# A transformer block with a Taylor-type layer and a ternary feed-forward layer on eight cores: float16 halves of x before the transposes, gate products ahead of up products, bit matrices in column pieces, and a split last part

## Chip, cores and metric

One Trainium2 chip, all 8 cores, one launch. Each core takes 256 of the 2048 tokens and the whole of the weights; no core talks to another. The metric is the device time of the slowest core in microseconds (us). A core has TensorE (PE, with its weight loads PEld), VectorE (DVE), ScalarE (ACT), GpSimd (POOL), SyncE (SP, which issues the loads) and 16 DMA engines.

## What is computed

With x of 2048 tokens by H = 512 and xn = layernorm(x), the output is x + attn(xn) + ffn(xn).

```
attn(xn):  u = xn @ up_w.T ; d = xn @ gate_w.T - point           # 128 columns each
           t0 = u ; t_m = t_(m-1) * d / m   (m = 1..6; from m = 5 only where |d| <= 2.5)
           sum over m of t_m @ W_m.T                             # 7 float matrices, 128 x 512
         + (silu(xn @ g.T) * (xn @ p.T)) @ down.T                # width 1248
ffn(xn):   xq = clip(round(xn * sqrt7 / (mean|xn| + eps)), -8, 7) per token
           w_q = clip(round(w / (mean|w| + eps)), -1, 1)         # for w_gate, w_up, w_down, width 1376
           prod = (xq @ up_q.T) * relu(xq @ gate_q.T)**2         # scaled by the means
           q8 = clip(round(prod * 127 / (max|prod| + eps)), -128, 127) per token
           q8 @ down_q.T * scales
```

The weights are float32 in memory, and their means, ternary values and float16 halves are made on the chip.

## The kernel before

**Float products in halves.** Each float32 operand is split into a float16 high half (ACT) and a float16 low half (DVE: value minus high half), and a product is three float16 products: high by high, and twice high by low. Weights are scaled by WS = 64 on the way.

**Tiles.** Two token tiles t of 128. The matrices multiplied from xn come in 11 pairs p: pair 1 is "s" (up_w and gate_w of attn), the others are 128 columns each of g and p of the float feed-forward layer (the last 96). `up(p)` is 24 matmuls of 256 tokens into one of four PSUM banks. `silu` (ACT) and `f_prod` (DVE) make h of a pair, `h_hi` and `h_lo` its halves; `term` (DVE) makes t_m, `t_hi` and `t_lo` its halves. `down(u)`, u = 0 to 16 (7 terms, 10 tiles of h), is 6 matmuls of 512 columns, three per token tile, summed over all u in two banks `acc`. Weight pairs are loaded into a ring of four raw buffers (L357) and split (`w_hi` L448, `w_lo` L586) into a ring of three; the down matrices likewise in groups DG (`d_hi` L454, `d_lo` L591).

**Head.** `stats`, `xc` (x less mean), `rstd` per token tile on DVE with a root on ACT; `rstd` also makes a diagonal of 1/std (L554). `xt(t)` transposes and scales in one step, as four float32 products of xc by that diagonal; `x_hi` and `x_lo` split the result in PSUM. `quant` makes xq, `xqt` transposes it. PE first runs 15 and then 4 and 2 matmuls on zeros.

**Ternary matrices.** Gate and up come in four pieces of 128 rows, w_down in five of up to three chunks of 128 rows. `bit_sum` (ACT, L462) sums absolute values per partition, POOL sums over partitions (`bit_total`, L409), `bit_means` (DVE) makes mean and scale, `round` (DVE L612 or ACT L467, by a list) and `clip` (DVE L618) make the values. The raw down matrix uses the buffer of the raw gate matrix, so SP waits for its rounds before it loads. `bp(n)`, n = 0 to 5 (token tile, third of the columns), multiplies gate and up by xqT into a pair of banks; it waits for the clips of both matrices. ACT then makes relu and square in one of two buffers, DVE the product (`b_prod` L666) and its maximum (`b_max` L673), then `b_scale`, `q8` (round, L696) and `q8c` (clip) for the whole token tile. q8 of tile 0 is transposed by two DMAs (L393), that of tile 1 on PE with copies on ACT (L504) and DVE. `bd(n)` (L837) multiplies by the down matrix, for tile 0 in 512 columns, for tile 1 in two halves of 256; it waits for all clips of the down matrix. `add_float` (L714) and `add_bit` (L722) end a part, which SP stores (L396).

**Order.** There is no scheduler on the chip: each engine runs its own written list (`LOADS`, `PE_ORDER`, `ACT_ORDER`, `DVE_ORDER`) strictly in order, and semaphores order the engines against each other. The end of the lists before:

```
PE_ORDER:  ... ('bp', 5), ('down', 14), ('down', 15), ('bd', 0), ('down', 16), ('q8t', 1, 0), ('q8t', 1, 1), ('bd', 1), ('bd', 2)
DVE_ORDER: ... ('b_scale', 0), ('d_lo', 8), ('h_lo', 5), ('q8', 0), ('bit_means', 2), ('b_prod', 3), ('q8c', 0), ('round', 2, 2), ('b_max', 3),
    ('clip', 2, 0), ('round', 2, 3), ('b_prod', 4), ('clip', 2, 1), ('b_max', 4), ('clip', 2, 2), ('round', 2, 4), ('clip', 2, 3),
    ('b_prod', 5), ('clip', 2, 4), ('b_max', 5), ('d_lo', 9), ('b_scale', 1), ('q8', 1), ('out_scale', 0), ('q8c', 1), ...
ROUND_ACT = [(1, 0), (1, 1), (2, 0), (2, 1)]      # rounds of matrix 1 (up) and 2 (down) that ACT makes
```

## Time and profile before

| | us |
|---|---|
| median of 2 runs | 94.92 (94.71 to 95.13) |
| the profiled execution | 95.62 |
| its slowest core, core 4, first to last instruction | 93.5 |
| its other cores | 88.5 to 91.2 |

The profile is of core 4 of that execution. The time holds what lies around the span too. A share of busy time is of the span; idle time of an engine counts only where it is on the path to the end. Times in rows are from the start of the span.

### The profile page before, as it was taken

What the parts mean: (1) busy time and instruction counts of PE and PEld (TensorE: products, weight loads), DVE (VectorE), ACT (ScalarE), POOL (GpSimd) and SP (SyncE); (2) the same over time, 40 slices, a digit from 0 to 9 for tenths busy, and PEclk for the clock granted to TensorE, in tenths of its full rate; (3) what the DMA queues carried; (4) which work ended last, traced back from release to release, by engine and by line L of the source; (5) the groups of instructions that cost most, each with busy time, mean ns of one, the idle gap of its engine ahead of it and who ended that gap; (6) DMA issues with size and microseconds to landing.
All of it is one profiled execution on the core that took longest, in us unless ns stands there. A gap on an engine that the chain in (4) does not pass through costs nothing.

```text
span 93.5 us, 1422 instructions; the slowest of 8 cores (88.5 to 93.5 us)
## 1 busy us (share of the span) xinstructions
PE 77.9 (83%) x501; PEld 49.3 (53%) x503; DVE 73.8 (79%) x165; ACT 63.0 (67%) x100; POOL 3.8 (4%) x8
## 2 busy tenths in 40 slices
PE   3993989999999999996991499999999970199780
PEld 1332767888868868874490244444344520034560
DVE  2079979999889595999678998579957899995940
ACT  5118599535799978947999993989749999100300
POOL 0000006200000001000002000000000100000000
PEclk9999999999999999999999999999999999958999
DMA  0989998999999999999993599999800007000032
GB/s 2 266 193 314 314 284 239 269 224 280 302 309 351 298 346 322 298 346 351 352 304 146 140 320 389 273 289 374 266 29 2 0 16 138 0 0 7 4 121 99
DMA packets 8598, 20.05 MB, mean 214 GB/s; under 512 B 2128, under 2 KB 2512, under 8 KB 8592
## 3 DMA queue, kind: packets, MB, share of 16 engines
q1 hardware_dynamic: 8448, 19.70, 68.7%
q10 hardware_dynamic: 144, 0.26, 0.9%
q8 instruction: 4, 0.07, 0.3%
q14 instruction: 2, 0.02, 0.1%
HBM read 19.08 MB, written 0.52 MB: 210 GB/s over the span
## 4 chain that ended last, share of the span: by engine, by line
issue 27%; DMA 25%; DVE 21%; PE 12%; ACT 9%; SPq 1%; POOLq 1%; POOL 1%; ACTq 0%
DMA w_bit_raw_up<-in_w_bu 12%; DMA w_down_raw<-in_w_all 8%; PE bank L837 7%; DMA xin<-in_x 5%; ACT w_bit L462 5%; DVE up_rings L586 4%; PE bank L749 2%; DVE w_bit_down L618 2%; DVE w_bit_down L612 2%; DVE st L532 1%; PE bank L796 1%; DVE w_down_split L591 1%; DVE prod_max_of_chunk L673 1%; DVE up_rings L666 1%; ACT w_down_split L454 1%
## 5 line engine op out<-in xcount | busy, mean ns | idle before, releaser
L780 PE MATMUL bank<-xT_split,up_rings 128*128 128x256 f16 (+1 forms) x264 | 30.3, 273 | 0.3 <-ACT xT_split L419 0.2
L780 PEld LDWEIGHTS bank<-xT_split,up_rings 128*128 128x128 f16 (+1 forms) x264 | 25.8, 100 | 4.8 <-ACT xT_split L419 0.7
L448 ACT ACTIVATE up_rings<-up_rings 128x1024 f16<-128x1024 f32 (+2 forms) x12 | 11.5, 962 | 3.9 <-DMA up_rings<-in_w_all 2.7
L796 PE MATMUL bank<-w_down_split,h_split 128*128 128x512 f16 (+1 forms) x60 | 13.9, 379 | 0.0
L591 DVE SCALAR_TENSOR_TENSOR w_down_split<-w_down_raw,w_down_split 128x1024 f16<-128x1024 f32 (+2 forms) x10 | 10.6, 1061 | 3.4 <-ACT w_down_split L454 3.4
L796 PE MATMUL bank<-w_down_split,term_split 128*128 128x512 f16 x42 | 9.9, 379 | 3.9 <-DVE w_down_split L591 3.9
L586 DVE SCALAR_TENSOR_TENSOR up_rings<-up_rings 128x1024 f16<-128x1024 f32 (+2 forms) x12 | 13.0, 1106 | 0.0
L454 ACT ACTIVATE w_down_split<-w_down_raw 128x1024 f16<-128x1024 f32 (+2 forms) x10 | 9.3, 926 | 3.8 <-DMA w_down_raw<-in_w_down 2.0
L837 PE MATMUL bank<-w_bit_down,up_rings 128*128 128x256 bf16 (+3 forms) x33 | 6.8, 369 | 5.6 <-DVE w_bit_down L618 5.0
L815 PE MATMUL bank<-w_bit,xqT 128*128 128x512 bf16 (+1 forms) x46 | 9.8, 356 | 0.1
L796 PEld LDWEIGHTS bank<-w_down_split,h_split 128*128 128x128 f16 (+1 forms) x60 | 5.9, 98 | 6.8
L844 PE MATMUL bank<-zeros 128*128 128x512 f16 x21 | 7.4, 517 | 1.5 <-DVE zeros L737 1.5
L796 PEld LDWEIGHTS bank<-w_down_split,term_split 128*128 128x128 f16 x42 | 4.0, 98 | 8.3 <-DVE w_down_split L591 4.4
L837 PEld LDWEIGHTS bank<-w_bit_down,up_rings 128*128 128x128 bf16 (+1 forms) x33 | 3.5, 110 | 8.8 <-DVE w_bit_down L618 5.5
L815 PEld LDWEIGHTS bank<-w_bit,xqT 128*128 128x128 bf16 x48 | 4.5, 98 | 5.1 <-DVE up_rings L666 0.7
L462 ACT ACTIVATE w_bit_down<-w_bit_raw_gate_down 128x1536 bf16<-128x1536 f32 (+2 forms) x5 | 5.7, 1132 | 1.8 <-DMA w_bit_raw_gate_down<-in_w_bd 1.8
L462 ACT ACTIVATE w_bit<-w_bit_raw_gate_down 128x1376 bf16<-128x1376 f32 x4 | 5.4, 1343 | 0.8 <-DMA w_bit_raw_gate_down<-in_w_bg 0.8
L504 ACT COPY up_rings<-bank 128x768 bf16<-128x768 bf16 x1 | 0.8, 798 | 7.5 <-PE bank L824 7.5
L462 ACT ACTIVATE w_bit<-w_bit_raw_up 128x1376 bf16<-128x1376 f32 x4 | 5.4, 1355 | 0.6 <-DMA w_bit_raw_up<-in_w_bu 0.6
L844 PEld LDWEIGHTS bank<-zeros 128*128 128x128 f16 x21 | 2.6, 127 | 5.1 <-issue 3.2
L652 DVE SCALAR_TENSOR_TENSOR h<-bank,silu_out 128x256 f32<-128x256 f32 (+1 forms) x10 | 4.2, 419 | 1.3 <-ACT silu_out L479 1.3
L666 DVE TENSOR_TENSOR up_rings<-bank,up_rings 128x512 f32<-128x512 f32 (+1 forms) x6 | 3.8, 632 | 1.3 <-ACT up_rings L499 1.2
(85 smaller groups left out, 93.6 us busy)
## 6 DMA issues: line engine op xcount, KB each, us to landing
up_rings<-in_w_all SPq DMA_DIRECT2D x9, 512.0 KB, 7.3
w_bit_raw_gate_down<-in_w_bg SPq DMA_DIRECT2D x4, 688.0 KB, 9.1
w_bit_raw_up<-in_w_bu SPq DMA_DIRECT2D x4, 688.0 KB, 13.1
w_down_raw<-in_w_down SPq DMA_DIRECT2D x4, 512.0 KB, 8.4
w_down_raw<-in_w_all SPq DMA_DIRECT2D x3, 512.0 KB, 10.5
w_bit_raw_gate_down<-in_w_bd SPq DMA_DIRECT2D x2, 768.0 KB, 8.9
w_bit_raw_gate_down<-in_w_bd SPq DMA_DIRECT2D x2, 512.0 KB, 13.2
up_rings<-in_w_all SPq DMA_DIRECT2D x2, 256.0 KB, 6.0
```

The lines of the kernel that those rows point to most:

```text
L448: nc.scalar.mul(split_pair(p, 0)[:, cols], raw_pair(p)[:, cols], WS).then_inc(w_hi, 1)
L454: nc.scalar.mul(split_group(g, 0), raw_group(g), WS).then_inc(d_hi, 1)
L462: nc.scalar.activation(dst, raw, ACT.Abs, accum_out=wabs[0:rows, n:n + 1]).then_inc(bit_abs, 1)
L586: nc.vector.scalar_tensor_tensor(split_pair(p, 1)[:, cols], raw_pair(p)[:, cols], WS, split_pair(p, 0)[:, cols], ALU.mult, ALU.subtract).t ...
L591: nc.vector.scalar_tensor_tensor(split_group(g, 1), raw_group(g), WS, split_group(g, 0), ALU.mult, ALU.subtract).then_inc(d_lo, 1)
L652: nc.vector.scalar_tensor_tensor(h32[0:rows, j, :], up_bank(p, 1)[0:rows, TOK:2 * TOK], 1.0 / WS, silu_out[0:rows, j % S_RING, :], ALU.mul ...
L666: nc.vector.tensor_tensor(prod[:, t, o:o + cols], pair_banks(n)[1][:, 0:cols], relu[:, n % 2, 0:cols], ALU.mult).then_inc(pair_used, 1)
L780: ins = nc.tensor.matmul(to, up_weights(p, wp, side, k), xT[:, xp, k, :], start=(k == 0 and wp == xp), stop=(k == KC - 1 and xp == 1))
L796: ins = nc.tensor.matmul(acc[t][:, :], a, down_weights(u, wp), start=(u == 0 and ap == wp), stop=(u == ND - 1 and ap == 1))
L815: ins = nc.tensor.matmul(pair_banks(n)[side][:, 0:cols], xqT[:, k, P * t:P * (t + 1)], WB[:, side, I * k + o:I * k + o + cols], start=(k = ...
L837: ins = nc.tensor.matmul(OUT_BANKS[n][:, lo:hi], q8T[0:rows, t, c, :], WBD[0:rows, H * c + lo:H * c + hi], start=(c == 0), stop=(c == NI - 1))
L844: nc.tensor.matmul(bank[7][:, :], zeros[:, 0:64].bitcast(F16), zeros[:, 0:256].bitcast(F16), start=True, stop=True)
```

## The change

- x: `n_hi` (ACT) and `n_lo` (DVE) make the float16 halves of the scaled, centred x before the transposes. PE transposes each half (`xt(t, part)`, float16), and after the first runs 11 `filler` matmuls on zeros. `x_hi` and `x_lo` copy out of PSUM in halves. `rstd` makes no diagonal. The constants come by ACT's queue, x of tile 1 by SP's. There are 12 warm-up matmuls and none between transposes.
- Pairs 0 and 1 are multiplied per token tile (`upt(p, t)`).
- Gate products (`bg`) come ahead of up products (`bu`); relu and square are kept for all columns (`gate2`, in the raw gate buffer), and `b_prod` reads them there. `prod` and `q8T` lie in the raw up buffer. The raw down matrix has a buffer of its own.
- The gate matrix comes in pieces of 512, 512 and 352 columns, the up matrix in six of 256 (the last 96), w_down in six pieces; each has semaphores of its own, so a product waits only for its columns. All weights lie in one stream in memory, in the order of `LOADS`, each block contiguous.
- q8 is rounded and clipped in two parts per tile (rounded on ACT but for one) and always transposed by DMA. `b_pre` is the part of `b_scale` that needs no maximum.
- The last three down units run part by part: 512 columns of tile 0, 384 of tile 1, then, after the bit product, the other 128 of tile 1 into a bank of their own, added by `add_rest`. `bd(t, k)` goes by pieces of the down matrix, 512 columns wide for both tiles.
- h is in seven batches, h32 in a ring of four; all four orders are new.

```diff
-DOWN_CHUNKS = [(0, 3), (3, 6), (6, 8), (8, 10), (10, 11)]
-ROUND_ACT = [(1, 0), (1, 1), (2, 0), (2, 1)]
+DOWN_CHUNKS = [(0, 2), (2, 4), (4, 6), (6, 8), (8, 10), (10, 11)]
 Q8T_PARTS = [(0, 6), (6, 11)]
-OUT_PARTS = [(0, 0, 512), (1, 0, 256), (1, 256, 512)]
-Q8T_SP = [(0, 0), (0, 1)]
+OUT_PARTS = [(0, 0, 512), (1, 0, 384), (1, 384, 512)]
+SPLIT_UNITS = 2
+GATE_COLS = [(0, 512), (512, 512), (1024, 352)]
+UP_COLS = [(0, 256), (256, 256), (512, 256), (768, 256), (1024, 256), (1280, 96)]
+FILLERS = 11
...
+    ('x', 0), ('x', 1), ('w', 0, 0), ('w', 0, 1), ('w', 1), ('w', 2), ('d', 0), ('w', 3), ('d', 1), ('w', 4),
+    ('w', 5), ('bit', 0, 0), ('w', 6), ('bit', 0, 1), ('w', 7), ('bit', 0, 2), ('w', 8), ('w', 9), ('d', 2),
+    ('bit', 1, 0), ('bit', 1, 1), ('bit', 1, 2), ('bit', 1, 3), ('bit', 1, 4), ('bit', 1, 5), ('w', 10), ('d', 3),
+    ('d', 4), ('d', 5), ('d', 6), ('bit', 2, 0), ('bit', 2, 1), ('bit', 2, 2), ('bit', 2, 3), ('bit', 2, 4),
+    ('bit', 2, 5), ('d', 7), ('d', 8), ('d', 9), ('q8t', 0, 0), ('q8t', 0, 1), ('q8t', 1, 0), ('q8t', 1, 1),
+    ('store', 0), ('store', 1), ('store', 2),
...
+ACT_ORDER = [
+    ('idh',), ('root', 0), ('x_abs', 0), ('n_hi', 0), ('root', 1), ('x_hi', 0, 0), ('w_hi', 0, 0), ('x_hi', 0, 1),
+    ('w_hi', 0, 1), ('n_hi', 1), ('w_hi', 1), ('tables',), ('x_hi', 1, 0), ('x_abs', 1), ('x_hi', 1, 1), ('w_hi', 2),
+    ('d_hi', 0), ('w_hi', 3), ('silu', 0), ('d_hi', 1), ('w_hi', 4), ('h_hi', 0), ('t_hi', 0), ('silu', 1),
+    ('xqT_copy', 0), ('xqT_copy', 1), ('t_hi', 1), ('w_hi', 5), ('silu', 2), ('t_hi', 2), ('bit_sum', 0, 0),
...
+    ('d_hi', 3), ('sq', 0), ('relu', 3), ('d_hi', 4), ('round', 1, 2), ('round', 1, 5), ('d_hi', 5), ('round', 1, 1),
+    ('relu', 4), ('silu', 9), ('relu', 5), ('sq', 1), ('bit_sum', 2, 0), ('sq', 2), ('sq', 3), ('sq', 4),
+    ('bit_sum', 2, 1), ('bit_sum', 2, 2), ('sq', 5), ('h_hi', 6), ('d_hi', 6), ('bit_sum', 2, 3), ('bit_sum', 2, 4),
+    ('d_hi', 7), ('bit_sum', 2, 5), ('q8', 0, 0), ('d_hi', 8), ('q8', 0, 1), ('d_hi', 9), ('q8', 1, 0),
+    ('round', 2, 2), ('round', 2, 1), ('round', 2, 3), ('round', 2, 5),
...
+    ('stats', 0), ('xc', 0), ('rstd', 0), ('stats', 1), ('xc', 1), ('rstd', 1), ('n_lo', 0), ('w_lo', 0, 0),
+    ('x_lo', 0, 0), ('x_lo', 0, 1), ('w_lo', 0, 1), ('n_lo', 1), ('w_lo', 1), ('expos',), ('x_lo', 1, 0),
+    ('x_lo', 1, 1), ('quant', 0), ('quant', 1), ('w_lo', 2), ('t_zero',), ('f_prod', 0), ('w_lo', 3), ('delta',),
+    ('term', 1), ('d_lo', 0), ('term', 2), ('w_lo', 4), ('term', 3), ('term', 4), ('t_lo', 0), ('term', 5),
...
+    ('round', 1, 0), ('b_pre', 0), ('clip', 1, 4), ('d_lo', 4), ('clip', 1, 0), ('clip', 1, 5), ('clip', 1, 2),
+    ('b_pre', 1), ('clip', 1, 1), ('d_lo', 5), ('f_prod', 9), ('b_prod', 0), ('b_prod', 1), ('b_max', 0),
+    ('b_max', 1), ('b_prod', 2), ('b_prod', 3), ('b_max', 2), ('b_prod', 4), ('b_scale', 0), ('b_max', 3),
+    ('b_max', 4), ('b_prod', 5), ('d_lo', 6), ('b_max', 5), ('h_lo', 6), ('b_scale', 1), ('d_lo', 7), ('q8', 1, 1),
+    ('d_lo', 8), ('q8c', 0, 0), ('q8c', 0, 1), ('bit_means', 2), ('d_lo', 9), ('q8c', 1, 0), ('round', 2, 0),
+    ('clip', 2, 2), ('q8c', 1, 1), ('clip', 2, 0), ('clip', 2, 1), ('round', 2, 4), ('clip', 2, 3), ('clip', 2, 4),
+    ('out_scale', 0), ('out_scale', 1), ('clip', 2, 5), ('add_float', 0), ('add_float', 1), ('add_bit', 0),
+    ('add_bit', 1), ('add_rest',),
...
+    ('xt', 0, 0), ('xt', 0, 1), ('upt', 0, 0), ('xt', 1, 0), ('xt', 1, 1), ('upt', 1, 0), ('upt', 0, 1),
+    ('upt', 1, 1), ('up', 2), ('xqt', 0), ('xqt', 1), ('up', 3), ('up', 4), ('up', 5), ('down', 0), ('up', 6),
+    ('down', 1), ('up', 7), ('up', 8), ('up', 9), ('bg', 0), ('bg', 1), ('down', 2), ('bg', 2), ('down', 3),
+    ('down', 4), ('bg', 3), ('up', 10), ('bg', 4), ('down', 5), ('bg', 5), ('down', 6), ('bu', 0), ('bu', 1),
+    ('bu', 2), ('bu', 3), ('bu', 4), ('bu', 5), ('down', 7), ('down', 8), ('down', 9), ('down', 10), ('down', 11),
+    ('down', 12), ('down', 13), ('last', 0), ('last', 1), ('bd', 0, 0), ('bd', 0, 1), ('bd', 0, 2), ('bd', 0, 3),
+    ('bd', 0, 4), ('bd', 0, 5), ('bd', 1, 0), ('bd', 1, 1), ('bd', 1, 2), ('bd', 1, 3), ('bd', 1, 4), ('bd', 1, 5),
+    ('last', 2),
...
+            def normalized_hi(t):
+                act.wait_ge(xc_ready, t + 1)
+                act.wait_ge(rstd_v, RSTD * (t + 1))
+                nc.scalar.activation(x16[:, 0, t, :], xc[:, t, :], ACT.Copy, scale=rs[:, t:t + 1]).then_inc(norm_hi, 1)
...
+            def normalized_lo(t):
+                dve.wait_ge(norm_hi, t + 1)
+                nc.vector.scalar_tensor_tensor(x16[:, 1, t, :], xc[:, t, :], rs[:, t:t + 1], x16[:, 0, t, :], ALU.mult,
+                                               ALU.subtract).then_inc(norm_lo, 1)
+
+            def x_lo(t, half):
+                dve.wait_ge(x_tp, 2 * t + 2)
+                k = slice(2 * half, 2 * half + 2)
+                nc.vector.tensor_copy(xT[:, 1, k, P * t:P * (t + 1)],
+                                      x_bank(t, 1)[:, H // 2 * half:H // 2 * (half + 1)].rearrange("p (k t) -> p k t", k=2)
+                                      ).then_inc(xlo_ready, 1)
...
+            def add_rest():
+                t, lo, hi = OUT_PARTS[-1]
+                dve.wait_ge(float_ready, len(OUT_PARTS))
+                dve.wait_ge(out_ready, TT)
+                nc.vector.scalar_tensor_tensor(res[:, t, lo:hi], rest[:, 0:hi - lo], 1.0 / WS, res[:, t, lo:hi],
+                                               ALU.mult, ALU.add).then_inc(out_ready, 1)
...
+            def filler(n):
+                for _ in range(n):
+                    nc.tensor.matmul(bank[4][:, 0:256], zeros[:, 0:64].bitcast(F16), zeros[:, 0:128].bitcast(F16), start=True,
+                                     stop=True)
+
+            def x_transposes(t, part):
+                pe.wait_ge(idh_ready, 1)
+                pe.wait_ge(norm_lo if part else norm_hi, t + 1)
                 for k in range(KC):
-                    ins = nc.tensor.matmul(acc[t][:, P * k:P * (k + 1)], xc[:, t, P * k:P * (k + 1)], dg[:, t, :],
-                                           start=True, stop=True)
+                    ins = nc.tensor.transpose(x_bank(t, part)[:, P * k:P * (k + 1)], x16[:, part, t, P * k:P * (k + 1)], idh[:, :])
                 ins.then_inc(x_tp, 1)
+                if t == 0 and part == 0:
+                    filler(FILLERS)
...
+            def up_tokens(p, t):
+                n = P_ROWS[p]
+                for side in range(2):
+                    to = up_bank(p)[0:n, TOK * side + P * t:TOK * side + P * (t + 1)]
+                    for wp, xp, half in [(wp, xp, half) for wp, xp in ((0, 0), (1, 0), (0, 1)) for half in range(2)]:
+                        if xp:
+                            pe.wait_ge(xlo_ready, 2 * t + half + 1)
+                        else:
+                            pe.wait_ge(xhi_ready, 2 * t + half + 1)
+                        if wp:
+                            pe.wait_ge(w_lo, p + 2 if p else side + 1)
+                        else:
+                            pe.wait_ge(w_hi, p + 2 if p else side + 1)
+                        for k in (2 * half, 2 * half + 1):
+                            ins = nc.tensor.matmul(to, up_weights(p, wp, side, k), xT[:, xp, k, P * t:P * (t + 1)],
+                                                   start=(k == 0 and wp == xp), stop=(k == KC - 1 and xp == 1))
+                if t == TT - 1:
+                    ins.then_inc(up_ready, 1)
...
+            def last_downs(part):
+                t, lo, hi = OUT_PARTS[part]
+                if part == len(OUT_PARTS) - 1:
+                    pe.wait_ge(side_used, NC * TT)
+                for u in range(ND - LAST_DOWNS, ND):
+                    if part == 0:
+                        down_operands(u)
+                    ins = down_tile(u, t, lo, hi, rest[:, 0:hi - lo] if part == len(OUT_PARTS) - 1 else None)
+                ins.then_inc(float_ready, 1)
...
+            def bit_gate(n):
+                if n < TT:
+                    pe.wait_ge(xqT_ready, n + 1)
+                else:
+                    pe.wait_ge(relu_ready, n - 1)
+                bit_product(GATE, n, GATE_BANKS[n % 2]).then_inc(gate_ready, 1)
+
+            def bit_side(n):
+                if n < TT:
+                    pe.wait_ge(relu_ready, NC * TT - 1 + n)
+                if n == TT:
                     pe.wait_ge(up_used, NP)
-                if n >= len(PAIR_BANKS):
-                    pe.wait_ge(pair_used, n - len(PAIR_BANKS) + 1)
-                for side in (GATE, UP):
-                    for k in range(KC):
-                        ins = nc.tensor.matmul(pair_banks(n)[side][:, 0:cols], xqT[:, k, P * t:P * (t + 1)],
-                                               WB[:, side, I * k + o:I * k + o + cols], start=(k == 0), stop=(k == KC - 1))
-                ins.then_inc(pair_ready, 1)
-
-            def q8_transposes(t, n):
-                c0, c1 = Q8T_PARTS[n]
-                pe.wait_ge(q8_ready, t + 1)
-                pe.wait_ge(pair_used, TT * NC)
+                bit_product(UP, n, SIDE_BANKS[n]).then_inc(side_ready, 1)
...
+            def bit_down(t, k):
+                c0, c1 = DOWN_CHUNKS[k]
+                if k == 0:
+                    pe.wait_ge(side_used, NC * TT)
+                pe.wait_ge(bit_clipped[DOWN][k], 1)
                 for c in range(c0, c1):
-                    ins = nc.tensor.transpose(q8_bank(n)[:, P * (c - c0):P * (c - c0 + 1)], q8[:, t, P * c:P * (c + 1)],
-                                              idb[:, :])
-                ins.then_inc(q8_tp, 1)
-
-            def bit_down(n):
-                t, lo, hi = OUT_PARTS[n]
-                if n == 0:
-                    clipped(pe, DOWN)
-                    pe.wait_ge(pair_used, TT * NC)
-                for c, (_, rows) in enumerate(I_CHUNKS):
-                    for i, (c0, _) in enumerate(Q8T_PARTS):
-                        if c == c0:
+                    for i, (q0, _) in enumerate(Q8T_PARTS):
+                        if c == q0:
                             pe.wait_ge(q8T_ready[t][i], 16)
-                    ins = nc.tensor.matmul(OUT_BANKS[n][:, lo:hi], q8T[0:rows, t, c, :], WBD[0:rows, H * c + lo:H * c + hi],
+                    rows = I_CHUNKS[c][1]
+                    ins = nc.tensor.matmul(BIT_BANKS[t][:, :], q8T[0:rows, t, c, :], WBD[0:rows, H * c:H * (c + 1)],
                                            start=(c == 0), stop=(c == NI - 1))
-                ins.then_inc(bit_ready, 1)
+                if c1 == NI:
```

## Rows read from the trace of the kernel before

**Rows 1.** Spans and granted clocks, by core

```profile
core 3: 88.5 us, clock 1.000
core 4: 93.5 us, clock 0.982
```

**Rows 2.** Page of core 4: busy us, share of the span, instructions

```profile
PE 77.9 (83%) x501; PEld 49.3 (53%) x503; DVE 73.8 (79%) x165; ACT 63.0 (67%) x100; POOL 3.8 (4%) x8
```

**Rows 3.** Stretches of core 4: length, busy (instructions) of PE, PEld, DVE, ACT, POOL, clock, DMA share, GB/s

```profile
0.00:9.00 9.00, 6.09 (x17) 2.29 (x18) 4.17 (x17) 3.54 (x7) 0.19 (x4) 1.00 0.67 187
9.00:16.00 7.00, 6.71 (x56) 5.23 (x55) 6.17 (x18) 5.89 (x13) 1.25 (x1) 1.00 0.97 280
16.00:50.00 34.00, 32.76 (x270) 26.09 (x267) 29.54 (x55) 26.86 (x43) 1.41 (x2) 1.00 0.97 310
...
80.00:86.00 6.00, 4.54 (x14) 1.75 (x15) 5.10 (x18) 0.00 (x0) 0.00 (x0) 0.72 0.00 0
```

**Rows 4.** Waits of core 4: total us, times, longest

```profile
PE bank L837 <- DVE w_bit_down L618: 5.0, 1, 5.0
...
PE bank L796 <- DVE w_down_split L591: 3.9, 2, 3.2
```

**Rows 5.** Timeline of core 4, tail: start, us, instruction, idle before it

```profile
73.35 0.47 POOL L409 PARTITION_ALL_REDUCE w_abs_total<-w_abs_sum  x1 [22.30 <-ACT w_bit_down L462]
...
81.12 0.28 DVE L618 TENSOR_SCALAR w_bit_down<-w_bit_down 96x512 bf16<-96x512 int16 x1
...
81.46 4.22 PE L837 MATMUL bank<-w_bit_down,up_rings 128*128 128x512 bf16 x11 [4.96 <-DVE w_bit_down L618]
...
90.88 0.48 DVE L722 SCALAR_TENSOR_TENSOR up_rings<-bank,out_scale,up_rings 128x256 f32<-128x256 f32 x1 [0.72 <-PE bank L837]
```

**Rows 6.** Timeline of core 2, tail

```profile
79.09 2.55 PE L837 MATMUL bank<-w_bit_down,up_rings 128*128 128x512 bf16 x11 [3.27 <-DVE w_bit_down L618]
```

**Rows 7.** Timeline of core 4, head

```profile
14.50 2.36 DVE L586 SCALAR_TENSOR_TENSOR up_rings<-up_rings 128x1024 f16<-128x1024 f32 x2
...
20.59 0.39 PE L758 MATMUL bank<-ident_bf,x_int 128*128 128x128 bf16 x4
```

**Rows 8.** Timelines of core 3 and core 5, 5 to 9 us, the last warm-ups

```profile
4.44 2.10 PE L844 MATMUL bank<-zeros 128*128 128x512 f16 x8
...
4.44 3.15 PE L844 MATMUL bank<-zeros 128*128 128x512 f16 x8
```

**Rows 9.** Timeline of core 4: an up pair, two down units, the q8 transposes

```profile
40.64 2.78 PE L780 MATMUL bank<-xT_split,up_rings 128*128 128x256 f16 x24
...
52.71 2.76 PE L796 MATMUL bank<-w_down_split,term_split 128*128 128x512 f16 x12 [3.18 <-DVE w_down_split L591]
...
86.81 0.78 PE L824 MATMUL bank<-ident_bf,prod_int 128*128 128x128 bf16 x11
```

**Rows 10.** Groups of core 4: busy us, mean ns of one, idle before

```profile
L591 DVE SCALAR_TENSOR_TENSOR w_down_split<-w_down_raw,w_down_split 128x1024 f16<-128x1024 f32 x7 | 8.6, 1222 | 3.0 <-ACT w_down_split L454 3.0
...
L448 ACT ACTIVATE up_rings<-up_rings 128x1024 f16<-128x1024 f32 x9 | 9.5, 1051 | 3.9 <-DMA up_rings<-in_w_all 2.7 <-PE bank L780 1.1
...
L467 ACT ACTIVATE w_bit<-w_bit_raw_up,r_w_mean 128x1376 int16<-128x1376 f32 x2 | 2.8, 1443 | 0.0
...
L673 DVE TENSOR_REDUCE prod_max_of_chunk<-up_rings 128x1 f32<-128x512 f32 x4 | 2.7, 680 | 0.0
...
L612 DVE TENSOR_SCALAR w_bit_down<-w_bit_raw_gate_down,r_w_mean 128x1024 int16<-128x1024 f32 x2 | 1.5, 748 | 0.0
...
L586 DVE SCALAR_TENSOR_TENSOR up_rings<-up_rings 128x512 f16<-128x512 f32 x2 | 1.3, 688 | 0.0
...
L618 DVE TENSOR_SCALAR w_bit_down<-w_bit_down 128x1024 bf16<-128x1024 int16 x2 | 0.8, 416 | 0.0
...
L666 DVE TENSOR_TENSOR up_rings<-bank,up_rings 128x512 f32<-128x512 f32 (+1 forms) x6 | 3.8, 632 | 1.3 <-ACT up_rings L499 1.2
```

**Rows 11.** Instructions of q8 (prod_int), core 4: ns min/median/max, first and last start

```profile
L393 SPq DMA_TRANSPOSE up_rings<-prod_int x2: 1265/1279/1293, 75.7 to 77.0; - x2
```

661 lines of the change are left out of this document (339 added, 322 removed), and 4 rows, old and new, of the table LOADS.

## The prediction, made before the changed kernel ran

> **What bounds the kernel now.** I read the spans of all cores first [rows 1]: the slowest, core 4, takes 93.5 us, core 3 88.5 us. The profiled execution took 95.62 us, so 2.1 us lie outside the span; the median of the runs shown is 94.92 us, 0.7 below the profiled one. All sums below are made on core 4 and against 95.62; at the end they are forecast as a median without a correction, since the 0.7 is smaller than what the sum leaves open.
>
> The totals come next [rows 2]: TensorE (PE) 77.9 us, VectorE (DVE) 73.8, ScalarE (ACT) 63.0. No engine fills the span, but three are within 15 us of each other, and the stretches show why the time is lost at the end. From 16 to 50 us PE is busy 32.8 of 34 us at the granted clock 1.00 while the loads run at 310 GB/s with the DMA engines 97% busy [rows 3]. Then come the waits [rows 4]: the bit product of the down matrix waits 5.0 us for a clip on DVE, the float down products 3.9 us for split weights. In the tail of core 4 [rows 5] the absolute sum of the last bit matrix reaches POOL at 73.35, the rounds and clips on DVE end at 81.40 (81.12 + 0.28), PE has been idle since 76.5, and the 11 products of 512 columns then take 4.22 us. The granted clock from 80 to 86 us is 0.72 [rows 3], a mix of the levels 1.2 and 2.4 GHz after PE idled; core 2 does the same 11 products in 2.55 [rows 6]. The last DVE addition ends at 91.36 and its store 2.1 us later. So the end of the kernel is a chain (last matrix, sum, mean, rounds, clips, product, second token tile), with both token tiles' quantization behind it.
>
> **Prices.** A pair of up matrices costs PE 2.78 us, two down units 2.76, so one costs 1.30 without the drain [rows 9]. Eleven products of 512 columns in 2.55 [rows 6], less one instruction's latency of 0.38, give 0.217 each. Eleven of 128 columns take 0.78, 0.056 each [rows 9]. On DVE a low half of 1024 columns is 1.22, but two in a row take 2.36, so successive instructions overlap by about 0.07 [rows 7, 10]. ACT: a high half of 1024 is 1.05 [rows 10], about 0.1 of it overlapped.
>
> **The head.** Removed: two scaled identities, 16 float32 products and the six warm-up matmuls among them. Added: a float16 high half on ACT (n_hi) and a low half on DVE (n_lo, 0.69 for 512 columns [rows 10]), 16 float16 transposes, 11 fillers of 256 columns (1.2 us, while DVE still makes n_lo), four half copies on each of ACT and DVE instead of two whole ones. The first pair of matrices and the S pair are now multiplied per token tile: 96 products of 128 columns instead of 48 of 256, 5.4 us for 5.6. Walking the orders: mean and root for tile 0 are ready at about 7.3, since its rstd no longer stands behind tile 1's statistics; n_hi ends at 8.0, n_lo at 9.9 and PE has tile 0's products from 10.3. w_lo(1) ends at 13.4 on DVE, tile 1's products end at 17.5, and up(2) waits until 18.15 for its low half, because both quantizations (1.5 us each) stand ahead of it. Up(2) and the two transposes of xq then end at 21.25. Before, the same point (three pairs and both transposes) is at 20.98 (20.59 + 0.39) [rows 7]. The head gives nothing: +0.3.
> Of the 128-column products no row shows a stream with weights that change between sums other than the 11 transposes; bounds 0.056 and 0.075 (their weight loads' spacing), I take 0.060, and the second end costs 0.5 more. The Trainium skill, "TensorE: Matmul & The Clock Gate", section "Back-to-back issue gap", puts the sustained spacing of load and matmul pairs of 128 columns at about 81 ns; the trace's 11 stand below it. By the page, the 48 unbroken ones would end 1.0 later, of which 0.65 fall into the wait for w_lo(2), and the sum would be 0.4 us higher.
>
> **The middle.** Gate and up products are split: six gate products (bg) are done as soon as the gate matrix is clipped, their relu squared on ACT and kept in the place of the raw gate matrix; the up products (bu) meet them later. No work is added on PE (32 products of 512 and 16 of 352 columns, 9.3 us). PE from 21.25: up(3) to up(9) 19.5 -> 40.7; down(0), down(1) 2.6 -> 43.3; bg(0), bg(1) 1.7 -> 45.1; down(2) to (4) and bg(2), bg(3) 5.4 -> 50.5; up(10) 2.8 -> 53.3; bg(4), down(5), down(6), bg(5) 4.1 -> 57.4. In ACT's and DVE's orders the operands of each are ready in time by my walk: the closest are w_lo(10) (DVE ready at 50.0 against 50.5) and the clips of the first up columns (57.25 against 57.4). One idle of DVE of 1.3 us appears near 46.6, where it waits for the high half of h behind three absolute sums on ACT.
> The bit matrices come in pieces of columns: 15 absolute sums instead of 13, some 0.3 us more on ACT. ACT also takes a round of the gate matrix, more of the others (+2.3 us by 1.44 for 1376 columns [rows 10]) and three of four q8 roundings (+2.6), and loses the copy of the q8 transposes (0.8). ACT goes from 63.0 to about 69.4, DVE from 73.8 to about 71.4. This is balance, not less work; cover for the ACT part is its 30 us of idle before [rows 2].
>
> **The loads.** Their bytes stay, 19.1 MB. Before, the down matrix waited on SP for the rounds of the gate matrix, whose buffer it used; it now has its own, and the q8 pieces and stores stand behind all loads on SP. By 16 us 3.6 MB have moved (9 us at 187, 7 at 280 GB/s); the remaining 15.4 MB at 310 take 49.8 us, so the last load lands at about 66 [rows 3]. By my walk ACT wants the last down group at 70.4. The loads have 4 to 5 us of cover.
>
> **The tail.** PE: bu(0) 0.9 -> 58.2; bu(1) to (5) 3.8 -> 62.0; seven downs 9.1 -> 71.1; the last three units for the first two parts, 9 products of 512 and 9 of 384 columns, 3.4, with 0.3 of wait for d_lo(9) -> 74.8; bd of tile 0, 2.4 -> 77.3.
> DVE from the first b_prod at 58.75: six products 3.8, six maxima 3.7 [rows 10], d_lo(6), (7) 2.4, d_lo(8), (9) 1.4, two scale chains 1.8, the one q8 rounding 0.5, four q8 clips 1.3, the mean 0.7, two rounds of 0.75 and six clips (five of 0.42, one 0.28) 3.9 [rows 10], h_lo 0.4, out_scale 0.4: 20.3, less 2.2 for the overlap of 36 instructions -> 76.9. The two chains meet: the last chunk of tile 0's product ends at 77.4. Tile 1's product, 11 of 512 columns, 2.4 -> 79.8; last part of the float product, 9 of 128 columns, 0.6 -> 80.4; add_rest 0.5 -> 80.95; store 2.1, as now -> a span of 83.1.
> The q8 transposes all go by DMA, issued on SP 1.28 each [rows 11]; clipped at about 71.4, 71.65, 73.2 and 74.5, the four land at 74.1, 75.4, 76.7 and 78.0 against needs of 74.85, 76.1, 77.4 and 78.7. That removes 0.8 of PE work and the wait of ACT and PE around it, with 0.7 of cover; if it is gone, it costs what is late, one for one. The 5.0 us wait [rows 4] goes because the clips run piece by piece beside the last float products, and the cold 1.7 us (4.22 less 2.55) go with it.
>
> **Handovers.** The walk gives each instruction its spacing and each handover almost nothing. PE to DVE or ACT costs the matmul's drain and a semaphore; some dozen bind on the way. I put 2.0 us for them, between 0.3 (nearly all fall into idle time) and 4, and 0.9 for the slowest of eight cores, though core 4 is already one of the late ones. Sum: 83.1 + 2.0 + 0.9 + 2.1 outside = **88.1 us**; against 95.62 it is 7.5 less, as much as the 5.0 us wait, the cold 1.7 and the 0.8 of transposes together; the 3.9 us of waits for split weights [rows 4] that also go are about what handovers and the slowest core put back.
>
> **Rivals.**
> (a) The clock in the head. The 12 warm-ups end near 6.4, some 1.2 before the 15 of now on core 4, and the clock rises at different times: eight warm-ups take 2.10 on core 3 and 3.15 on core 5 [rows 8], so with 0.217 each at the full clock [rows 6] and twice that at half of it, it rose near 4.9 and 7.0. A core like 5 has no work from 6.4 to 8.1 and may stay at 1.2 GHz through the fillers (2.4 for 1.2) and the first products: +1.9, **90.0**. For it: core 5; against: the fillers themselves.
> (b) A late wait of over a few us, most likely of ACT's queue (dense from 44 to 75 us), idles PE and the clock falls again for bd: 2.0 of wait and 1.7 of cold clock, **91.8**.
> (c) The change does not shorten the path: the loads slow down. With ACT's need for the last group 12.7 us ahead of the end and 5.0 put on, time = landing + 17.7. At 15.4 MB and 260 GB/s the landing is 75.2: **92.9**; down to 244 GB/s it stays within 2%.
> (d) Slower than before: the same place, below 244 GB/s, since all blocks now come one after the other from one contiguous stream; at 230 the landing is 83, **100.7**. Against both: 310 GB/s over 34 us [rows 3] with the same bytes per partition or more.
>
> **Chances.** Forecast, 85.4 (handovers at 0.3 and no share for the cores) to 90: 0.62. Better than 85.4: 0.02. (a) 0.13, (b) 0.10, (c) 0.08, (d) 0.05. The range 85.4 to 92.0 holds the forecast, (a) and (b). Faster by over 2% (about what a measurement of this kernel tells from no change), below 93.0: 0.87; within 0.08; slower 0.05.
>
> **What would show it.** Right: both xq transposes done near 21; the wait of the bit down product for a clip below 1 us; PEclk full after 74 us; ACT busy near 69; the last load by 67; last DVE addition near 83 to 84. Wrong: a low clock between 8 and 14 us (a); PE idle over 2 us after 45 us, and what released it (b); ACT or DVE waiting for loads in the second half (c, d). A share I can't see is how far single late operands shift three queues at once: each order is fixed, so a delay on one engine is passed on, and that is what would make the sum too low.

## The result: 84.53 us, 10.9% less than before

The changed kernel takes 84.53 us (median of 11 runs, 84.0 to 86.11) against 94.72 (10 runs, 94.04 to 95.47) for the kernel before on the same chip: ratio 0.8912, 95% interval [0.8879, 0.8944]. The forecast was 88.1, range 85.4 to 92.0: the direction and most of the size are right, and the measured time lies 0.9 us below the range. The profiled execution took 85.56, 1.0 over its median, as the profiled one of before took 95.62, 0.9 over the 94.72. Ratios leave out executions over 1.5% above their kernel's fastest or with one half of the chip's cores slower at a lower clock; medians, where one is given, are of all executions.

### The profile after

Spans of the cores; the slowest is now core 6 [rows 1]. The eight spans average 82.3 us against 90.4 before, 8.0 less, while the slowest one is 9.8 less: the cores also lie closer together.

```profile
core 2: 82.8 us, clock 0.979
...
core 6: 83.7 us, clock 1.000
```

The page of core 6: busy us, share of the span, instructions; then the granted clock and the DMA share in 40 slices [rows 2].

```profile
PE 75.3 (90%) x540; PEld 48.1 (57%) x540; DVE 70.3 (84%) x165; ACT 67.8 (81%) x115; POOL 3.0 (4%) x8
...
PEclk9999999999999999999999999999999999999999
DMA  0989998999999999999999998999982000358123
```

ACT took over 4.8 us and DVE gave up 3.5. PE is busy 2.6 us less and idle 8.4 us instead of 15.6. The DMA share falls away from the 31st slice (63 us) on: nearly all loads have landed there.

Stretches of core 6: length, busy (instructions) of PE, PEld, DVE, ACT, POOL, clock, DMA share, GB/s [rows 3].

```profile
16.00:50.00 34.00, 32.27 (x267) 24.25 (x264) 29.99 (x56) 30.90 (x54) 0.90 (x2) 1.00 1.00 336
50.00:70.00 20.00, 20.00 (x109) 10.68 (x108) 19.57 (x46) 20.00 (x36) 0.46 (x1) 1.00 0.64 201
70.00:74.00 4.00, 4.00 (x21) 1.88 (x20) 3.96 (x14) 3.99 (x6) 0.00 (x0) 1.00 0.25 50
74.00:80.00 6.00, 5.58 (x28) 2.52 (x27) 4.42 (x12) 1.92 (x3) 0.00 (x0) 1.00 0.56 131
```

From 50 to 74 us all three engines are all but full at once, and the clock stays at 2.4 GHz in the tail where core 4 of before showed 0.72 (of its other cores only core 0 fell there, to 0.70). The loads run at 336 GB/s, not 310; over the cores it is 328 to 339, and 308 to 316 before.

Waits of core 6 [rows 4]: total us, times, longest. The 5.0 us for a clip of the down matrix is gone; what is left is small and sits in the middle, behind a late load. For its weights ACT waits 3.8 us in all on core 6, 1.4 at most on any other core, and not at all on cores 2 and 5. In the tail PE waits for the last q8 transpose, 0.8 to 1.0 us on cores 2 to 5.

```profile
DVE w_up_split L624 <- ACT w_up_split L479: 2.3, 1, 2.3
...
ACT w_bit L495 <- DMA w_bit_raw_gate<-in_weights: 2.0, 2, 1.4
...
PE bank L932 <- DMA w_bit_raw_up<-w_bit_raw_gate: 0.4, 1, 0.4
```

Timeline of core 6, head: start, us, instruction, idle before it [rows 7, 8]. The transposes of xq end at 20.69 (20.08 + 0.61).

```profile
1.21 5.01 PE L940 MATMUL bank<-zeros 128*128 128x512 f16 x12 [1.21 <-DVE zeros L797]
...
7.61 1.36 PE L806 MATMUL bank<-zeros 128*128 128x256 f16 x11
...
12.86 4.77 PE L840 MATMUL bank<-xT_split,w_up_split 128*128 128x128 f16 x68 [0.69 <-DVE w_up_split L624]
...
20.08 0.61 PE L823 MATMUL bank<-ident_f,x_int 128*128 128x128 f16 x8
```

On core 6 the clock of the head is full. On cores 2 and 5 it is not: core 5 shows 0.59 from 7 to 10 us and 0.76 from 10 to 12, and core 2, in the same columns as above:

```profile
10.00:12.00 2.00, 2.00 (x20) 1.96 (x19) 1.68 (x5) 1.98 (x4) 0.00 (x0) 0.50 0.84 268
```

Timelines of core 6, tail, PE, then the last DVE addition and SP's queue: the bit product of tile 0 follows the float products without a gap, that of tile 1 stands behind the fourth q8 transpose [rows 5, 11].

```profile
65.70 9.40 PE L869 MATMUL bank<-w_down_split,h_split 128*128 128x512 f16 x45
74.94 3.84 PE L932 MATMUL bank<-w_bit_down,w_bit_raw_up 128*128 128x512 bf16 x17
79.20 1.24 PE L932 MATMUL bank<-w_bit_down,w_bit_raw_up 128*128 128x512 bf16 x5 [0.42 <-DMA w_bit_raw_up<-w_bit_raw_gate]
80.28 0.67 PE L869 MATMUL bank<-w_down_split,h_split 128*128 128x128 f16 x9
```

```profile
81.34 0.29 DVE L786 SCALAR_TENSOR_TENSOR w_bit_raw_gate<-bank,w_bit_raw_gate 128x128 f32<-128x128 f32 x1
```

```profile
71.39 5.26 SPq L410 DMA_TRANSPOSE w_bit_raw_up<-w_bit_raw_gate  x4
```

### The profile page after: what moved, and what is told of

It reads as the page before. It is cut to its first block, busy times and chain, and to the rows that moved or that the text cites. A ratio compares the mean times of both kernels' runs of the same rounds, so it can differ in the third digit from the quotient of the medians.

```text
span 83.7 us, 1587 instructions; the slowest of 8 cores (80.8 to 83.7 us)
## 1 busy us (share of the span) xinstructions
PE 75.3 (90%) x540; PEld 48.1 (57%) x540; DVE 70.3 (84%) x165; ACT 67.8 (81%) x115; POOL 3.0 (4%) x8
## 4 chain that ended last, share of the span: by engine, by line
DMA 29%; PE 24%; DVE 22%; issue 9%; SPq 7%; ACT 5%; DVEq 0%; ACTq 0%
DMA w_bit_raw_gate<-in_weights 16%; PE bank L904 12%; DMA w_up_raw<-in_weights 9%; PE bank L869 8%; SPq L410 5%; DMA w_bit_raw_up<-w_bit_raw_gate 4%; DVE w_up_split L624 4%; ACT w_up_split L479 4%; DVE w_down_split L629 4%; PE bank L858 3%; DVE prod_max_of_chunk L714 3%; DVE w_bit L647 2%; PE bank L932 1%; DVE x_int L618 1%; SPq L388 1%
## 5 line engine op out<-in xcount | busy, mean ns | idle before, releaser
L858 PE MATMUL bank<-xT_split,w_up_split 128*128 128x256 f16 (+1 forms) x216 | 24.9, 273 | 1.2 <-DVE w_up_split L624 1.2
L858 PEld LDWEIGHTS bank<-xT_split,w_up_split 128*128 128x128 f16 (+1 forms) x216 | 21.0, 101 | 4.8 <-DVE w_up_split L624 2.1
L624 DVE SCALAR_TENSOR_TENSOR w_up_split<-w_up_raw,w_up_split 128x1024 f16<-128x1024 f32 (+2 forms) x12 | 13.3, 1107 | 2.5 <-ACT w_up_split L479 2.3
L869 PE MATMUL bank<-w_down_split,h_split 128*128 128x512 f16 (+5 forms) x69 | 13.3, 351 | 0.0
L479 ACT ACTIVATE w_up_split<-w_up_raw 128x1024 f16<-128x1024 f32 (+2 forms) x12 | 11.6, 971 | 1.4 <-DMA w_up_raw<-in_weights 1.4
L869 PEld LDWEIGHTS bank<-w_down_split,h_split 128*128 128x128 f16 (+1 forms) x69 | 6.4, 97 | 6.9 <-DVE w_down_split L629 0.4
L869 PE MATMUL bank<-w_down_split,term_split 128*128 128x512 f16 x42 | 10.0, 379 | 0.0
L840 PE MATMUL bank<-xT_split,w_up_split 128*128 128x128 f16 x96 | 7.1, 217 | 0.9 <-DVE w_up_split L624 0.7
L840 PEld LDWEIGHTS bank<-xT_split,w_up_split 128*128 128x128 f16 x96 | 6.1, 96 | 1.6 <-issue 1.3
L495 ACT ACTIVATE w_bit<-w_bit_raw_gate 128x2048 bf16<-128x2048 f32 (+1 forms) x3 | 5.2, 1734 | 2.0 <-DMA w_bit_raw_gate<-in_weights 2.0
L869 PEld LDWEIGHTS bank<-w_down_split,term_split 128*128 128x128 f16 x42 | 4.1, 98 | 4.3
L495 ACT ACTIVATE w_bit_down<-w_bit_raw_down 128x1024 bf16<-128x1024 f32 (+1 forms) x6 | 6.0, 1017 | 0.0
L495 ACT ACTIVATE w_bit<-w_bit_raw_up 128x1024 bf16<-128x1024 f32 (+1 forms) x6 | 5.8, 973 | 0.0
```

Source lines behind the costliest of these rows:

```text
L479: nc.scalar.mul(split_pair(p, 0)[:, cols], raw_pair(p)[:, cols], WS).then_inc(w_hi, 1)
L495: nc.scalar.activation(dst, raw, ACT.Abs, accum_out=wabs[0:rows, n:n + 1]).then_inc(bit_abs, 1)
L624: nc.vector.scalar_tensor_tensor(split_pair(p, 1)[:, cols], raw_pair(p)[:, cols], WS, split_pair(p, 0)[:, cols], ALU.mult, ALU.subtract).t ...
L840: ins = nc.tensor.matmul(to, up_weights(p, wp, side, k), xT[:, xp, k, P * t:P * (t + 1)], start=(k == 0 and wp == xp), stop=(k == KC - 1 a ...
L858: ins = nc.tensor.matmul(to, up_weights(p, wp, side, k), xT[:, xp, k, :], start=(k == 0 and wp == xp), stop=(k == KC - 1 and xp == 1))
L869: ins = nc.tensor.matmul(acc[t][:, lo:hi] if to is None else to, a, down_weights(u, wp)[:, lo:hi], start=first, stop=(u == ND - 1 and ap = ...
```

## The experiments

In each line "+x" is the ratio less 0.8912, times 94.7 us: the cost against the changed kernel. Each expectation states its theories itself. The question behind them: do loads, DVE and ACT have the cover that the walk gave them, and if not, which laying out of their work in time brought the gain?

**What is on the path.** One idle instruction of about 1 us on one engine in the middle:

```diff
 DVE_ORDER: ... ('bit_means', 1), +('idle',), ('w_lo', 10)        # delay_dve: memset of 1024 float32
 ACT_ORDER: ... ('bit_sum', 1, 5), +('idle',), ('h_hi', 5)        # delay_act: copy of 1024
 PE_ORDER:  ... ('bg', 1), +('idle', 5), ('down', 2)              # delay_pe: 5 matmuls of 512 on zeros
```

> The changed kernel with one memset of 1024 float32 columns more on DVE (about 1.1 us), put between the mean of the up matrix and the low half of pair 10, near 49 us. Theory (dense queues: after about 44 us the three orders run nearly without idle time and the end is their sum, so handovers cost next to nothing): the end moves by the whole 1.1 us, from 84.5 to 85.6. Rival (loads set the pace to the end): no move, 84.5. Rival (some 2 us of handovers lie on the path, so DVE has idle time to lose behind this place): a move of 0.5 or less, and the idle time of DVE after 49 us shrinks by the rest.

> The changed kernel with one copy of 1024 columns more on ACT (1.05 us, 0.95 with the overlap), behind the sixth absolute sum of the up matrix, near 48 us. Theory (dense queues): ACT is busy without a gap from there to 76 us and DVE waits for its high halves, sums and squares; +0.9, 85.4. Rival (loads): 84.5. Rival (DVE alone is the bound and ACT has slack): +0.3 or less.

> The changed kernel with five matmuls of 512 columns on zeros more (1.1 us) between the second gate product and down unit 2, near 45.6 us. Theory (dense queues, with PE the one that waits for the others): the trace shows PE waiting 0.4 us near 50 and 0.45 near 57.8 for relu on ACT, and the low 0.4 at 79, so a part of the 1.1 is absorbed; +0.5, 85.0. Rival (PE is the bound): +1.1, 85.6. Rival (loads): 84.5.

Measured: 0.9086 [0.8973, 0.92], 0.9095 [0.8994, 0.9196] and 0.9015 [0.8919, 0.911], so +1.6, +1.7 and +1.0, each known to about 1 us. DVE and ACT pass their delay on to the end. Of delay_pe the interval, +0.1 to +1.9, holds both its theory (+0.5) and the rival that PE is the bound (+1.1), so it does not decide between them.

**The loads.** 512 KB more, ahead of the first gate piece or in the middle; 512 KB less (pair 5's); and the stream read in rows per partition instead of block after block. less_load multiplies pair 4's weights again in pair 5's place.

```diff
 LOADS: ... ('w', 5), +('extra',), ('bit', 0, 0)                  # extra_load
 LOADS: ... ('w', 9), +('extra',), ('d', 2)                       # late_extra_load
 LOADS: ... -('w', 5), ('bit', 0, 0)                              # less_load
-weights[at:at + rows * cols]
+weights[0:rows, at:at + cols]                                    # strided_stream
```

> The changed kernel with one load of 512 KB more on SP, ahead of the first piece of the gate matrix (1.6 us at 330 GB/s), into a buffer that is empty then. Theory (dense queues, with their start set by the landing of the gate pieces, for which ACT waited 0.6 and 1.4 us): the wait for the second gate piece at 30.8 grows by up to 1.6 and is passed on to the end in part, +0.5 to +1.5 (85.0 to 86.0). Rival (loads far ahead, as the prediction had it: 4 to 5 us of cover): no move, 84.5.

> After with a second copy of 512 KB asked for behind the ninth pair of matrices, in the middle of the kernel, instead of ahead of the first gate piece (that cost +1.9 to 2.7 us). Theory: the loads set the pace only until the gate matrix is in; from then on they have the cover that the walk gave them, so this one costs 0 to +0.5, ratio 0.89 to 0.897. Rival: the loads have no cover anywhere up to 48 us, then the 512 KB cost their 1.6 us at 336 GB/s again, +1.6 to +2.5, ratio 0.908 or more.

> The changed kernel without the load of weight pair 5 (512 KB, 1.6 us at 330 GB/s); ACT and DVE split the raw values of pair 4 a second time in its place, so all other work stays and the result of pair 5's columns is wrong. Theory (the start of the dense part is set by the landing of the gate pieces): the waits for them (0.6 and 1.4 us on core 6) go, what follows starts 1 us earlier; -1.0, ratio to the kernel before 0.881. Rival (loads far ahead, the cover of 4 to 5 us in the prediction): 0.891, no move. With the extra load's +1.5 to +2.7 on the other side, a move of -1.6 or more would say that loads pace the kernel to its end.

> The changed kernel with the same blocks, loaded in the same order and with the same bytes per partition, but from an array of 128 long rows (a row of each block is some 149 KB of memory behind the last) instead of one contiguous stream. Theory A (the contiguous stream gives the rate, 336 GB/s from 16 to 50 us against 310 before): the rate falls to about 310, the second gate piece lands some 2 us later and the end moves by 1 to 2 us, 85.5 to 86.5. Theory B (the rate is that of a queue that is never empty, whatever the layout): rate and time as now, 84.5.

Measured: 0.9193 [0.9089, 0.9297] (+2.7), 0.9086 [0.8981, 0.9192] (+1.6), 0.887 [0.8813, 0.8926] (-0.4) and 0.8878 [0.8775, 0.8981] (no difference). extra_load cost more than its theory's +0.5 to +1.5, and my theory of late_extra_load fell: the cover that I gave the loads from the gate matrix on isn't there. The waits of its core 2 say where the bytes are missed: on ACT's high halves of up pairs, and on its absolute sums of the up matrix, which in the changed kernel wait 0.5 us at most (core 0), and not at all on core 2:

```profile
ACT w_up_split L485 <- DMA w_up_raw<-in_weights: 2.2, 4, 1.5
ACT w_bit L501 <- DMA w_bit_raw_up<-in_weights: 2.1, 2, 1.2
```

With 512 KB less only 0.4 us comes back, where its theory had 1.0 and the interval, -0.9 to +0.1, holds nothing as well. I read this as loads that stand just at the edge: more of them costs at once, less gives little, since the engines are dense too.

**The gate products.** gate_late puts all six gate products directly before the up products, their relu and squares after the rounds of the up matrix, as in the kernel before.

```diff
 PE_ORDER:  ('up', 9), -('bg', 0..5 between the downs), ... ('down', 6), +('bg', 0), ..., ('bg', 5), ('bu', 0)
 ACT_ORDER: relu and sq 0 to 5 moved behind ('silu', 9)
```

> The changed kernel with all six gate products behind down unit 6, right before the up products, and their relus and squares moved back on ACT accordingly. Theory (dense queues): the up products start some 3 us later, because PE waits for d_lo(2) and the term halves near 44 to 47 with nothing to put there, and DVE's products, maxima and q8 all follow; +3, 87.5. Rival (the place of the gate products is indifferent since PE's work is the same): 84.5 to 85.

Measured 0.929 [0.9185, 0.9396]: +3.6, the largest single share that a run found. Its wait, on core 0, is new:

```profile
DVE w_bit_raw_up L707 <- ACT w_bit_raw_gate L540: 3.3, 1, 3.3
```

DVE's first product waits there for a square of the gate on ACT. DVE on the same core, the mean and the last clip of the down matrix:

```profile
74.19 0.15 DVE L637 TENSOR_REDUCE w_abs_whole<-w_abs_total 128x1 f32<-128x6 f32 x1
...
78.97 0.28 DVE L653 TENSOR_SCALAR w_bit_down<-w_bit_down 96x512 bf16<-96x512 int16 x1
```

In the changed kernel core 0 has them at 69.76 and 74.55. So with the late gate products the mean comes 4.4 us later on this core, which is the slowest of gate_late, and they leave the 5.1 us from the mean to the last clip as they are. The other lists of gate_late stay laid out for early gate products, so its 3.6 need not be what the kernel before would gain from them.

**The clips by piece.** clip_whole gives the changed kernel the old wait back; before_clip_by_piece takes it from the kernel before.

```diff
+if k == 0 and t == 0:                                            # clip_whole
+    for i in range(PIECES[DOWN]):
+        pe.wait_ge(bit_clipped[DOWN][i], 1)
```

```diff
-clipped(pe, DOWN)                                                # before_clip_by_piece
+if n == 0 and c == c0:                                           # c0: first chunk of piece i
+    pe.wait_ge(bit_clip, BASE[DOWN] + i + 1)
```

> The changed kernel in which the first bit down product waits for the clips of all six pieces of the down matrix, as the kernel before did. Theory (dense queues; the wait went because everything ahead of it on DVE and ACT ends earlier): PE starts it near 76.6 instead of 74.9, 17 products of 512 columns then end near 80.3 and the q8 transposes absorb the 0.4 that PE waits for them now; +1.0, 85.5. Rival (the prediction's words: the 5.0 us wait went because the clips run piece by piece): +5 less the 0.4, 89. A cold clock would show in the granted clock from 74 us on and add up to 1.7.

> The kernel before with one edit: the first bit down product waits for each piece's clip where it comes to it, instead of for all of them. Theory (the 5.0 us wait has a second chain right behind it): on core 4 it starts near 77.4 instead of 81.46, down(16) then waits for d_lo(9) until 82.4 and ends near 84, and the PE transposes of q8 wait for its clip at 85.3 instead of starting at 86.8; -1.5 at most, ratio 0.985 to 1.0. Rival (the prediction's sum, in which the wait of 5.0 and the cold 1.7 us count in full): -5 to -6.7, ratio 0.93 to 0.95.

clip_whole: 0.901 [0.8852, 0.9167], +0.9, between -0.6 and +2.4. On its core 6 PE waits 1.72 us for the last clip, and then no more for the transposed q8:

```profile
75.07 4.91 PE L934 MATMUL bank<-w_bit_down,w_bit_raw_up 128*128 128x512 bf16 x22 [1.72 <-DVE w_bit_down L653]
```

before_clip_by_piece: median 96.08 us beside 96.33 for before in the same job. The six executions scatter from 93.05 to 97.58 (before: 94.41 to 97.12), too widely and too few for a ratio, but the spans of all their cores average 91.07 us (48) against 90.98 (88 of before). So the 5.0 us of wait were not a gain; one of some tenths isn't excluded. Its core 0 shows what came in the place of the clips, PE in both lines:

```profile
79.96 2.55 PE L839 MATMUL bank<-w_bit_down,up_rings 128*128 128x512 bf16 x11 [2.36 <-DVE up_rings L666]
...
84.06 0.79 PE L824 MATMUL bank<-ident_bf,prod_int 128*128 128x128 bf16 x11 [0.26 <-DVE prod_int L702]
```

In the code the bit product also waits until DVE's last product (L666) has read its banks, and that ends 0.2 us ahead of the last clip: in before at 81.20 (80.69 + 0.51) against 81.40.

```profile
80.69 0.51 DVE L666 TENSOR_TENSOR up_rings<-bank,up_rings 128x352 f32<-128x352 f32 x1
```

The transposes then wait for tile 1's q8. PE waits for three results of one dense queue, one behind the other.

**DVE behind the last mean.** In before (core 4) DVE's work from the mean of the down matrix to the clip of tile 1's q8, and the same in the changed kernel (core 6), from the mean to the last clip; the columns are those of the stretches.

```profile
73.85:85.31 11.46, 6.50 (x24) 2.39 (x22) 11.18 (x32) 6.00 (x8) 0.00 (x0) 0.85 0.16 31
```

```profile
71.50:76.57 5.07, 5.07 (x27) 2.52 (x26) 5.04 (x19) 4.41 (x5) 0.00 (x0) 1.00 0.56 110
```

DVE is all but full in both, for 11.5 us before and 5.1 after. Two runs ask whether DVE's queue is the path: a delay inside this stretch in before, and in the changed kernel the three q8 roundings given back to DVE. They stand ahead of the mean in its list, so the second run lengthens the way to the mean, not the 5.1 us behind it.

```diff
 DVE_ORDER (before): ('q8c', 0), ('round', 2, 2), +('idle',), ('b_max', 3)     # before_delay_dve
 ACT_ORDER (after): -('q8', 0, 0), -('q8', 0, 1), -('q8', 1, 0)                # q8_rounds_on_dve
 DVE_ORDER (after): +('q8', 0, 0), +('q8', 0, 1), ('q8', 1, 1), ... +('q8', 1, 0), ('bit_means', 2)
```

> Before with one memset of 1024 float32 (1.1 us) on VectorE near 76 us, behind the first round of the down matrix. Theory (in before the end is DVE's unbroken 11.4 us from the mean of the down matrix, 73.85, to the clip of tile 1's q8, 85.3, with the clips' wait only one reader of it): ratio 1.010 to 1.014, +0.9 to +1.3. Rival (PE's own sequence behind a wait that something else releases sets it, DVE has slack): ratio below 1.005.

> After with all four q8 roundings on VectorE, as before the change, instead of three on ScalarE (ACT has 2.6 us less to do, DVE 1.6 us more, ahead of the rounds and clips of the down matrix). Theory (the DVE work that lies behind the last mean sets the end, 5.1 us of it in after, 11.4 us in before; taking it from DVE is where much of the gain comes from): +1.0 to +1.8, ratio 0.902 to 0.910. Rival (the balance between ACT and DVE doesn't matter, both queues are as dense): 0 to +0.4, ratio below 0.896.

Measured: 1.0237 [1.0086, 1.0388] against before (+2.3 where 0.9 to 1.3 was forecast; the interval holds the forecast, and not the rival's below 1.005) and 0.9048 [0.8932, 0.9163] (+1.3), as the theory had it. So DVE's stretch behind the last mean is on the path of the kernel before, and in the changed kernel it matters which engine rounds q8.

**Head and tail, one edit each.**

```diff
-FILLERS = 11
+FILLERS = 0                                                      # no_fillers
-OUT_PARTS = [(0, 0, 512), (1, 0, 384), (1, 384, 512)]
+OUT_PARTS = [(0, 0, 512), (1, 0, 512)]                           # last_part_whole
 LOADS:     -('d', 1) after ('w', 3), +('d', 1) after ('bit', 0, 1); its halves behind w_hi(7), w_lo(7), down(1) behind up(7)  # order_tuned
 DVE_ORDER: +('q8c', 0, 0), ('q8', 1, 1), ('d_lo', 8), -('q8c', 0, 0)
```

> The changed kernel without the 11 matmuls on zeros in the head, so that PE idles 1.4 us more between the first two transposes. Theory (they hide in a wait and the clock stays at its full level without them, as the granted clock of the head was 1.00): no move, 0.891, the granted clock from 8 to 16 us 1.00 on all cores. Rival (a) of the prediction (clock in the head): some core shows a clock near 0.5 from 8 us on and the time rises by 1 to 2 us, 0.902 to 0.912.

> After without the split of tile 1's last float part: its 512 columns run in one product of 9 matmuls ahead of the bit products, and add_rest goes. PE then does 9 matmuls of 128 columns (0.6 us) earlier instead of at the end, and the last DVE addition follows the bit product directly. Theory (the tail waits for q8 of tile 1 and the clips, not for PE's float work): the end moves by -0.6 to 0, ratio 0.884 to 0.893. Rival: PE is the path from 70 us on, then the split is neutral within 0.2 as well, but the wait for the transposed q8 shrinks to nothing; +0.6 if the bit product of tile 1 is pushed back by its full 0.6 and nothing is saved behind it.

> The changed kernel with the load of down group 1 behind the second gate piece (its high half behind w_hi(7), its low half behind w_lo(7), down(1) behind up(7)), so that the gate pieces land some 1.6 us earlier, and with the clip of the first q8 part ahead of the q8 rounding on DVE. Theory (gate pieces set the start of the dense part): -0.5 to -1.0, ratio 0.881 to 0.886. Rival (down group 1 then becomes late for down(1), or pair 6 and 7 are what lands late): 0.891 or above.

> The changed kernel unchanged, as the base for the three kernels run with it: 84.5 by both theories, ratio to the kernel before 0.891.

Measured: no_fillers 0.891 [0.8834, 0.8987], last_part_whole 0.8936 [0.887, 0.9003], order_tuned 0.8973 [0.8908, 0.9037], after_again 0.8912 [0.8796, 0.9029]. None of the three edits gains, against the -0.5 to -1.0 forecast for order_tuned; no version here beats the changed kernel beyond the measurement's uncertainty. My theory of no_fillers, a full clock without them, fell: on seven of eight cores the clock does fall. Core 0 without them, and then with them, 10 to 12 us:

```profile
10.00:12.00 2.00, 2.00 (x22) 2.00 (x20) 1.94 (x6) 1.98 (x3) 0.00 (x0) 0.50 0.97 276
```

```profile
10.00:12.00 2.00, 1.85 (x29) 1.60 (x28) 1.56 (x4) 1.36 (x2) 0.00 (x0) 1.00 1.04 352
```

PE does 24 products in 2.77 us instead of 2.08, and then has no wait for w_lo(1) where it had 0.86. Core 0 starts up(2) at 17.79 without and 17.70 with fillers. The 0.891 speaks for four of the six executions (84.3 to 85.28 us, three of them in the ratio). The other two took 94.84 and 95.08 us, with two and four cores at mean granted clocks of 0.82 to 0.86 and spans of 91.9 to 93.3. No execution on record of a kernel with the fillers has a core below 0.93; some of the kernel before, which has other warm-ups, do. Whether the fillers keep a core out of this is open.

## Why the prediction was wrong in size, step by step

**What failed: the end of the sum.** The walk gave a span of 83.1. To this the step "Handovers" added 2.0 for handovers and 0.9 for the slowest core. The slowest core measured 83.7, so the two terms together measured 0.6 where 2.9 stood. It is the 2.0 that has nothing to show: core 2, whose first statistics start at 5.16 us as on core 4 of before (5.18), ends at 82.8, 0.3 below the walk, and the slowest core stands the allowed 0.9 beyond it. The other part is the correction that was not made: the profiled execution of before stood 0.9 over the median of this job (0.7 over that of the runs shown), and that of after 1.0 over its own. 88.1 less 2.3 less 0.9 is 84.9; the 0.4 that are left to 84.53 are the time outside the span (1.9, 85.56 less 83.7, for 2.1) and the 1.0 in the place of 0.9. The range's lower end kept the handovers at 0.3 and also kept that 0.9: 85.4 less 0.9 is 84.5. That the walk's end fits core 6 so well is in part luck, since its x landed 0.8 early and late loads took that back.

**Why handovers were cheap.** At 43.87 PE starts the gate products (walk 43.3), at 57.82 the up products (57.4), at 74.94 the bit products (74.8). From 50 to 74 PE isn't idle at all: where all queues are full, as I read it, an operand is ready ahead of its reader, and a handover falls into its queue. What binds seems rarer than the dozen that I counted. This is read from these waypoints; no run prices a handover by itself. The last DVE addition, forecast for 83 to 84, ended at 81.63 (81.34 + 0.29), where the walk without handovers had 80.95.

**What the 7.5 us were put down to.** The sum equated the gain with the wait for clips (5.0), the cold clock (1.7) and the transposes (0.8). As bookkeeping of PE these did go; for the 5.0, two thirds of the sum, the cause is refuted. Taking the clip's wait alone from the kernel before left the mean span where it was (91.07 against 90.98), and putting a whole wait for clips into the changed kernel cost 0.9, at most 2.4. The name in the list of waits was the later, by 0.2 us, of two results of one DVE queue. For the cold clock and the transposes no run stands by itself. What runs support as causes: gate products and squares early (3.6 when undone, by an earlier mean) and the q8 roundings on ACT (1.3 when undone). That tile 1's products and maxima left the stretch behind the last mean, 11.5 to 5.1 us, is seen in the traces and its 11.5 are on the path of before; what it brought, and by which part of the new order, no run shows. The shares can't be added up: no run undoes both. The other 3.9 us, waits of the float down products for split weights, were said to be put back by handovers and the slowest core; they were not. The down products (L869) of core 6 no longer wait for them, and 1.2 us of waits for low halves are left on the up products (L858).

**The loads.** Two terms off in opposite directions: the rate was 336 GB/s where 310 was taken, and the last load landed by 67 as said (from 66.9 on the page shows no traffic until the q8 transposes); but "4 to 5 us of cover", read off at the last load, was not the cover of the loads. Pieces in the middle have none on core 6: the second gate piece let ACT wait 1.44 us until 30.76, and DVE and PE behind it, which is why core 6 stands 0.5 us behind the walk at 43.87 though its x landed 0.8 earlier. 512 KB more cost 1.6 to 2.7 us. On core 2, which starts 0.8 us later, ACT waits for no weights. Rivals (c) and (d) did not occur, since they had the loads slower than 310 GB/s. That bytes can set the end was theirs, but it is decided by those ahead of a piece at 30 to 45 us, not at the last group.

**The head** was right: the transposes of xq end at 20.69 on core 6, whose x landed 0.8 early, and at 21.64 on core 2, where it landed as walked; the walk had 21.25. Of the 128-column products the 68 unbroken ones took 4.77 us, (4.77 - 0.16) / 67 = 0.069 each with about 0.16 for the last one's drain, between my bounds 0.056 and 0.075 and above the 0.060 I took: 0.9 us more for all 96. (The 5.4 us written for the 96 goes by 0.056; at 0.060 it is 5.8.) The Trainium skill, "TensorE: Matmul & The Clock Gate", section "Back-to-back issue gap", puts pairs of a weight load and a product of 128 columns at about 81 ns; these 68 lie below it, at 69. Rival (a) did occur, with the fillers, on cores 2 and 5: on core 2 the fillers took 1.89 us for 1.36 and the first 24 products 2.45 for 2.08. Its price of 1.9 did not: the clock was full again for the 68 (4.77 us), PE no longer waited for w_lo(1) where core 6 had 0.69, and core 2 ends 0.9 ahead of core 6.

**The tail** came as walked on core 6, with one term too small: the last of the four q8 transposes landed 3.7 us after its issue (the median of the four is 2.8), not 2.7, so that its cover of 0.7 was used up and PE waited 0.42. On cores 2 to 5 it took up to 4.2 or 4.3 and PE waited 0.8 to 1.0. Rival (b) did not occur. ACT (67.8 for 69.4) and DVE (70.3 for 71.4) were each a little below the estimate; the terms priced for ACT under "The middle" add up to 4.4, which gives 67.4 and not 69.4.

**Open**: how much of the 10.2 us each part of the new order brings, beyond the shares found by undoing; what the cold clock in the tail of before cost, which fell on two of its eight cores; whether the 1.6 and 1.7 us for delays of about 1 us are more than the delay or only scatter; whether the fillers guard against the two executions of 95 us; and what two DMA queues for the loads would do in the middle, which wasn't tried.

## What to carry to other kernels

A wait in the list names the last releaser only. Before it is counted as a gain, look what the waiting engine, and every other reader, needs next from the same queue: if that queue runs without a gap to the end, the gain is the work that can leave it, not the wait. The cover of loads must be read at each piece, not at the last one. And when a walk already uses durations and spacings of a profiled execution, ask of a general term for handovers what it stands for (here 2.0 us measured nothing), and take off what that execution stood over the median.

## What the runs showed of the hardware

Queued loads on one queue landed late: pieces of 512 to 1024 KB took 9 to 14 us from issue to landing (medians on core 6). A stream read in one block and the same read in rows per partition took equal time (0.8912 and 0.8878); the rate was 328 to 339 GB/s per core with eight cores loading, and 327 in rows on core 6. Four transposing DMAs held SP's queue 1.28 us each, in a row; over the eight cores the slowest of the four landed 3.5 to 4.3 us after its issue, the median 2.8 to 3.0. And a granted clock near half for some 3 us in the head cost no visible time on core 2 of the changed kernel, which ended 0.9 us ahead of the slowest core, nor in the four executions without fillers that took 84.3 to 85.28 us.
